# SyncE fetches the table rows of 18 chunks row by row, in place of 18 GpSimd gathers

## What was changed

The chunks of unit 123 and the first six of unit 124 get a place of their own, `side_rows`, where no ring slot is reused. SyncE writes it with one DMA per edge, 71 floats to one partition: from unit 6 to unit 113, in three loops of six turns of six units, it loads 21 or 22 source numbers into registers behind each unit's store and own-row load, and issues as many DMAs. GpSimd skips these 18 gathers in both attention passes, and still makes all of the last pass's. ScalarE's strip copies and TensorE's sums read the chunks from the new place; at unit 124 the copy is in two parts. Ahead of unit 122's strip, ScalarE waits until all 2,304 rows have landed. Three semaphores are shared with earlier loads under new names (those renames are left out here).

```diff
@@ -109,6 +109,13 @@
     ZEROED = (P + LATE * W) // 4
     assert 4 * ZEROED == P + LATE * W and ZEROED <= P
 
+    SIDE, SIDES, SIDE_W = NU - 8, 18, 71
+    SIDE_LOOPS = 3
+    SIDE_TURNS = (NU - RING) // RING // SIDE_LOOPS - (1 if SIDE_LOOPS == 2 else 0)
+    SIDE_STEP = SIDES * P // (SIDE_LOOPS * SIDE_TURNS)
+    assert SIDE_LOOPS * SIDE_TURNS * SIDE_STEP == SIDES * P and P % SIDE_STEP == 0 and GW <= SIDE_W <= HALF
+    assert SIDES <= 2 * G and SIDE_TURNS * SIDE_STEP <= G * D
+
     SPREADS = [0, RING, 36, 68, 100, NU]
 
     def landed(p, c, each, tail, each3=None, tail3=None):
...
@@ -119,13 +126,18 @@
             each, tail = each3, tail3
         return 16 * each * c.q + 16 * (before + (tail if c.at_least(NU - 1) else each))
 
+    def came_aside(p, c, count):
+
+        return sum(count(min(SIDES - G * i, G)) for before in range(2) for i in range(-(-SIDES // G))
+                   if (SIDE + i) % RING == c.s and (before < p or before == p and c.at_least(SIDE + i)))
+
     def first_landed(p, c):
 
-        return landed(p, c, 1, 1, 2, 2)
+        return landed(p, c, 1, 1, 2, 2) - 16 * came_aside(p, c, lambda m: 1)
 
     def rest_landed(p, c):
 
-        return landed(p, c, G - 1, LASTC - 1, G - 2, LASTC - 2)
+        return landed(p, c, G - 1, LASTC - 1, G - 2, LASTC - 2) - 16 * came_aside(p, c, lambda m: m - 1)
 
     def chunks(c):
         return LASTC if c.at_least(NU - 1) else G
...
@@ -262,7 +274,8 @@
         cut3 = [sb_over_x(f"cut3{k}", [P, LONG + 1], BF16) for k in range(2)]
         row_out = [sb_over_x(f"row_out{k}", [W, D]) for k in range(2)]
 
-        sb_over_x("rest_of_x", [P, 1520])
+        side_room = sb_over_x("side_room", [P, SIDES * HALF])
+        sb_over_x("rest_of_x", [P, 1520 - SIDES * HALF])
         rows = sb_over_x("rows", [P, RING * G * 2 * D])
 
 
...
@@ -525,6 +538,20 @@
         rows_g = rows[:, 0:RING * G * HALF].rearrange("p (c w) -> p c w", w=HALF)
         rows_e = rows[:, :].rearrange("p (c w) -> p c w", w=2 * D)
         rows_of = (rows_g, rows_g, rows_e)
+
+
+        side_rows = side_room[:, :].rearrange("p (c w) -> p c w", w=HALF)
+        side_src = logit3[0:SIDE_LOOPS, :, :].rearrange("p c d -> p (c d)").bitcast(I32)[:, 0:SIDE_TURNS * SIDE_STEP]
+        side_in, side_before = (src0_aside0_in, src_aside1_in), (16, 48)
+
+        def beside(c):
+
+            return min(max(SIDES - G * (c.u - SIDE), 0), G) if c.at_least(SIDE) else 0
+
+        def chunk_rows(c, j):
+            if j < beside(c):
+                return side_rows[:, G * (c.u - SIDE) + j, :]
+            return rows_g[:, G * c.s + j, :]
 
         raw_space = x_tab[0:D, XPART - 8:XPART, :].rearrange("p b c -> p (b c)")
         raw_t = [raw_space[:, 4 * P * k:4 * P * k + 4 * P] for k in range(2)]
...
@@ -1035,6 +1062,32 @@
                 else:
                     sp.dma_start(out[bass.ds(at, W), :], row_out[k][:, :]).then_inc(row_stored, 32)
 
+            def fetch_side_rows(p, c, h):
+
+                if SIDE_STEP == P:
+                    k, r0 = c.q - 1, 0
+                else:
+                    k, r0 = c.q - 1 - SIDE_TURNS * h, SIDE_STEP * h
+                t0, t1 = [SIDE_STEP * (c.s + i) // RING for i in range(2)]
+                at = SIDE_STEP * (c.q - 1 - SIDE_TURNS * h)
+                _, nodes = nc.values_load_multi_w_load_instructions(side_src[h:h + 1, bass.ds(at + t0, t1 - t0)],
+                                                                    engines=(mybir.EngineType.SP,))
+                for t, node in zip(range(t0, t1), nodes):
+                    r = r0 + t
+                    sp.dma_start(side_rows[r:r + 1, bass.ds(k, 1), 0:SIDE_W].rearrange("p a w -> p (a w)"),
+                                 tab[p][bass.ds(node, 1), HALF:HALF + SIDE_W]).then_inc(side_in[p], 16)
+
+            def units_aside():
+
+                for u in range(RING):
+                    yield unit(u), None
+                for h in range(SIDE_LOOPS):
+                    with sp.Fori(1 + SIDE_TURNS * h, 1 + SIDE_TURNS * (h + 1)) as q:
+                        for s in range(RING):
+                            yield Unit(q, s), h
+                for u in range(RING * (1 + SIDE_TURNS * SIDE_LOOPS), NU):
+                    yield unit(u), None
+
             for p in range(3):
                 if p == 2:
                     sp.wait_ge(rel_spread, 16 * NU)
...
@@ -1054,7 +1107,7 @@
                 sp.wait_ge(most_ready, NU * p + 1)
                 sp.sem_inc(go, 1)
                 fetch_cuts(p, unit(2))
-                for c in units(sp):
+                for c, h in units_aside() if p < 2 else ((c, None) for c in units(sp)):
                     n = NU * p + c.u
                     if p == 1:
                         run = rel_row[bass.ds(UE * c.u, 1)].offset
...
@@ -1074,10 +1127,21 @@
                         copy_dst()
                         sp.dma_start(end_i[:, :], bass.AP(dst.tensor, (NU - LATE) * UE, [[0, P], [UE, LATE]])).then_inc(end_in, 16)
                         sp.dma_start(src_wide, src[0:UE].partition_broadcast(W)).then_inc(end_in, 16)
+                    if p == 0 and c.below(5) and c.at_least(4):
+                        if SIDE_STEP == P:
+                            asides = src[UE * SIDE:UE * SIDE + SIDES * P].rearrange("(h e) -> h e", h=SIDE_LOOPS)
+                        else:
+                            asides = src[UE * SIDE:UE * SIDE + SIDES * P].rearrange("(k h e) -> h k e", h=SIDE_LOOPS, e=SIDE_STEP)
+                        sp.dma_start(side_src if SIDE_STEP == P else side_src.rearrange("h (k e) -> h k e", e=SIDE_STEP), asides)\
+                            .then_inc(dst_aside_in, 16)
+                    if p == 0 and c.below(RING) and c.at_least(RING - 1):
+                        sp.wait_ge(dst_aside_in, 96 + 16)
                     if not c.below(1):
                         store(p, c.plus(-1))
                         if not c.at_least(NU - RING + 1):
                             fetch_own(p, c.plus(RING - 1))
+                    if h is not None:
+                        fetch_side_rows(p, c, h)
                 store(p, unit(NU - 1))
                 if p < 2:
                     sp.wait_ge(row_stored, 32 * NU * (p + 1))
...
@@ -1117,7 +1181,10 @@
                         pool.wait_ge(share_ready, 4 * (n - RING + 1))
                         pool.wait_ge(own3_ready, c.u - 3)
                     pool.sem_inc(go, 1)
-                    for j in range(chunks(c)):
+                    if p < 2 and beside(c) == G:
+                        pool.wait_ge(sums_ready, n - RING + 2)
+                        pool.sem_inc(go, 1)
+                    for j in range(beside(c) if p < 2 else 0, chunks(c)):
                         if p < 2 and j == G - 1 and not c.below(RING):
                             pool.wait_ge(sums_ready, n - RING + 2)
                             pool.sem_inc(go, 1)
...
@@ -1826,22 +1893,32 @@
 
             def strip_of(p, c):
 
-                n, at = NU * p + c.u, G * c.s
-                a_src = rows_g[:, :, D + 1:GW]
-                act.wait_ge(rows_in[c.s], rest_landed(p, c))
-                act.wait_ge(first_in[c.s], first_landed(p, c))
+                n, at, m = NU * p + c.u, G * c.s, chunks(c)
+                heads_of = slice(D + 1, GW)
+                if beside(c.plus(1)) > beside(c):
+                    act.wait_ge(side_in[p], side_before[p] + 16 * P * SIDES)
+                if beside(c) < m:
+                    act.wait_ge(rows_in[c.s], rest_landed(p, c))
+                if beside(c) == 0:
+                    act.wait_ge(first_in[c.s], first_landed(p, c))
                 if not (p == 0 and c.below(1)):
                     act.wait_ge(strip_used, n)
                 if not c.below(1):
-                    before = G * c.plus(-1).s + G - 1
-                    nc.scalar.activation(strip[:, 0, :], a_src[:, before, :], ACT.Copy).then_inc(strip_ready, 1)
+                    nc.scalar.activation(strip[:, 0, :], chunk_rows(c.plus(-1), G - 1)[:, heads_of], ACT.Copy)\
+                        .then_inc(strip_ready, 1)
                 else:
                     act.sem_inc(strip_ready, 1)
-                m = chunks(c)
-                nc.scalar.activation(strip[:, 1:m + 1, :], a_src[:, at:at + m, :], ACT.Copy).then_inc(strip_ready, 1)
+                b = beside(c)
+                if b > 0:
+                    first = G * (c.u - SIDE)
+                    copied = nc.scalar.activation(strip[:, 1:b + 1, :], side_rows[:, first:first + b, heads_of], ACT.Copy)
+                if b < m:
+                    copied = nc.scalar.activation(strip[:, b + 1:m + 1, :], rows_g[:, at + b:at + m, heads_of], ACT.Copy)
+                copied.then_inc(strip_ready, 1)
                 if not c.at_least(NU - 1):
-                    act.wait_ge(first_in[c.plus(1).s], first_landed(p, c.plus(1)))
-                    nc.scalar.activation(strip[:, G + 1, :], a_src[:, G * c.plus(1).s, :], ACT.Copy)\
```

(38 more changed lines are left out.)

## The program it belongs to

```python
def _gat(x, src, dst, W, att_src, att_dst, bias, n):
    xw = (x @ W).reshape(n, H, D)
    a_src = jnp.einsum('nhc,hc->nh', xw, att_src)
    a_dst = jnp.einsum('nhc,hc->nh', xw, att_dst)
    logits = jax.nn.leaky_relu(a_src[src] + a_dst[dst], NEG_SLOPE)
    m = jax.ops.segment_max(logits, dst, num_segments=n)
    ex = jnp.exp(logits - m[dst])
    s = jax.ops.segment_sum(ex, dst, num_segments=n)
    alpha = ex / (s[dst] + EPS)
    msg = xw[src] * alpha[..., None]
    out = jax.ops.segment_sum(msg, dst, num_segments=n)
    return out.mean(axis=1) + bias
...
h = _gat(x, src, dst, W1, att_src1, att_dst1, b1, n) + (x @ lW1 + lb1)
h = jax.nn.relu(h)
out = _gat(h, src, dst, W2, att_src2, att_dst2, b2, n) + (h @ lW2 + lb2)
...
x = _layernorm(x + _L0_gnn_ref(x, edge_index, ...), axis=-1)
x = _layernorm(x + _L1_gnn_ref(x, ..., src, dst), axis=-1)
```

## Baseline

| | us |
|---|---|
| median of 3 runs | 5930.68 (5928.68 to 5930.68) |
| the profiled execution | 5938.33, its span 5936.2 |
| GpSimd (POOL) busy | 4436.8, 75% of the span |
| TensorE (PE) busy | 3915.2, 66% |
| VectorE (DVE) busy | 3696.4, 62% |
| ScalarE (ACT) busy | 2972.5, 50% |
| share of the chain that ended last | POOL 70%, issue 24%, DVE 2%, PE 2%, DMA 1% |

### Its profile

The page is one execution under the profiler, slowest core; times in us unless marked ns, Lnnn a source line. Parts: engine busy times, 40 slices in busy tenths (PEclk is TensorE's granted clock), DMA queues, the critical chain, the costliest instruction groups (busy, mean ns, idle before and its releaser), DMA issues.

```text
span 5936.2 us, 87092 instructions
## 1 busy us (share of the span) xinstructions
PE 3915.2 (66%) x22163; PEld 3598.6 (61%) x22163; DVE 3696.4 (62%) x9532; ACT 2972.5 (50%) x5706; POOL 4436.8 (75%) x4701
## 2 busy tenths in 40 slices
PE   5655555555555666666666666667777777777776
PEld 5555555555555555555555555567777777777776
DVE  5544444444444655555555555568888888888888
ACT  3333333333333355555555555556666666666665
POOL 6777777777777777777777777767777777777775
PEclk7666556566666666655656555665656566566555
DMA  6322222222222222222222222223333333333332
GB/s 161 85 63 63 63 63 63 62 59 62 63 63 63 64 67 67 67 67 66 66 66 65 64 67 67 67 77 89 87 90 90 90 90 90 89 89 90 90 90 66
DMA packets 329982, 445.96 MB, mean 75 GB/s; under 512 B 139031, under 2 KB 231263, under 8 KB 329321
## 3 DMA queue, kind: packets, MB, share of 16 engines
q0 software_dynamic: 150112, 217.80, 16.1%
q10 hardware_dynamic: 25824, 132.87, 6.8%
q1 hardware_dynamic: 153960, 94.29, 6.1%
HBM read 408.55 MB, written 40.09 MB: 76 GB/s over the span
## 4 chain that ended last, share of the span: by engine, by line
POOL 70%; issue 24%; DVE 2%; PE 2%; DMA 1%; POOLq 1%; ACT 0%; SPq 0%; ACTq 0%; DVEq 0%
POOL rows L1124 70%; PE psum L2363 1%; DVE psum L1375 0%; DVE most L1380 0%; PE psum L2238 0%; DMA x_bias<-in_L_gnn_lb 0%; PE psum L2178 0%; DMA tab<-x_tab 0%; DVE rel_run L1362 0%; DVE psum L1705 0%; DVE psum L1695 0%; DMA w_heads<-in_L_gnn_W 0%; DMA rows<-tab,idx_now 0%; POOLq L1111 0%; PE psum L2250 0%
## 5 line engine op out<-in xcount | busy, mean ns | idle before, releaser
L1124 POOL DMA_INDIRECT rows<-tab,idx_now x4641 | 4381.9, 944 | 1446.4 <-issue 1413.5
L2238 PE MATMUL psum<-share,rows 128*65 128x132 f32 (+10 forms) x6240 | 1167.2, 379 | 0.4 <-DVE share L1440 0.4
L1375 DVE TENSOR_TENSOR_SCAN psum<-cut,psum 48x224 f32<-48x224 bf16 (+3 forms) x524 | 450.2, 882 | 1093.3 <-PE psum L2209 1077.0
L2238 PEld LDWEIGHTS psum<-share,rows 128*65 128x65 f32 x6240 | 1084.3, 222 | 5.5 <-DVE share L1440 0.5
L2209 PE MATMUL psum<-ident,strip 128*48 128x128 f32 (+1 forms) x786 | 208.0, 401 | 1027.5 <-ACT strip L1844 1027.3
L2363 PE MATMUL psum<-own,hot_t 112*128 112x64 f32 x3126 | 641.5, 397 | 318.3 <-DVE mix L1647 316.0
L2363 PEld LDWEIGHTS psum<-own,hot_t 112*128 112x128 f32 x3126 | 619.8, 307 | 343.3 <-issue 247.4
L2209 PEld LDWEIGHTS psum<-ident,strip 128*48 128x48 f32 (+1 forms) x786 | 82.9, 133 | 1112.0 <-issue 1098.8
L2379 PE MATMUL psum<-hot,prob 128*128 128x112 f32 x3120 | 660.3, 405 | 5.1 <-DVE prob L1641 5.1
L2379 PEld LDWEIGHTS psum<-hot,prob 128*128 128x128 f32 x3120 | 641.1, 316 | 5.2 <-DVE prob L1641 5.2
L1822 ACT ACTIVATE hot_t<-away,ones 112x1536 bf16<-112x1536 f32 (+2 forms) x393 | 616.1, 1568 | 12.8
(11 more groups left out here) (280 smaller groups left out, 5627.5 us busy)
## 6 DMA issues: line engine op xcount, KB each, us to landing
rel_t<-rel_row ACTq DMA_DIRECT2D x128, 672.0 KB
rows<-tab,idx_now POOLq DMA_INDIRECT x4641, 2.5
rel_t<-rel_runs ACTq DMA_DIRECT2D x64, 672.0 KB
own<-tab SPq DMA_DIRECT2D x262, 63.0 KB
cut<-cut_row SPq DMA_DIRECT2D x130, 120.2 KB
tab<-row SPq DMA_DIRECT2D x130, 112.0 KB
tab<-row SPq DMA_DIRECT2D x130, 63.0 KB
own<-tab SPq DMA_DIRECT2D x131, 56.0 KB
```

The costliest lines, as they stand in the source:

```text
L1124: nc.gpsimd.indirect_dma_start(rows_of[p][:, G * c.s + j, 0:D] if raw else rows_of[p][:, G * c.s + j, :], None, x if raw else halves[p], b ...
L1375: done = nc.vector.tensor_tensor_scan(running, cuts[:, 0:-1], values, NEG, ALU.add, ALU.max)
L2238: done = nc.tensor.matmul(summed[:, :, LO[j]:HI[j]], rows_g[:, at + j, 0:D + 1], of[:, j, :, 0:SUBS[j]], start=not opened, stop=j == chunk ...
```

## Expected

The prediction took GpSimd's gathers to bound both attention passes; removing 36 brings at most 45.0 us, of which it took 20 us in the first and 5 in the second: 5930.7 - 25 = 5906 us, range 5882 to 5975 us.

## On the chip

Change in run time: +10.3%.

| | before | after |
|---|---|---|
| median | 5933.33 us (8 runs) | 6546.59 us (8 runs) |
| range | 5928.68 to 5936.03 us | 6541.72 to 6554.19 us |
| span of the profiled execution | 5936.2 us | 6545.0 us |
| GpSimd busy | 4436.8 us | 4402.7 us |

The ratio is 1.1034, with a 95% interval of 1.1022 to 1.1046: the kernel is 613 us slower. The forecast was 5906 us.

A forecast was written before the change was run, and what follows sets the result against it.

The forecast's parts named there:

- GpSimd sets the pace of the kernel before at 1.249 us a gather: Both attention passes: each gather takes 0.944 us plus about 0.30 us of issue; twelve make a unit of 15 us.
- what the skip is worth by itself: Both attention passes: 18 gathers fewer in each, 45.0 us at most, of which 25 us were taken as gain.
- a gain of 20 us in the first pass and 5 in the second: Pass ends: ScalarE makes up nearly all of 22.5 us in the first; in the second GpSimd waits for the table.
- ScalarE's extra work there: End of second attention pass: ScalarE also does the late one-hots, so its strips waited only 0 and 0.34 us.
- SyncE's unit in the second pass would be 13.6 us, with little room: SyncE, second attention pass: 4.1 + 8.5 + 1 = 13.6 us stays under the 15 us between two stores.
- 4.1 us of its own issues: SyncE, second attention pass: its own four issues fill 3010.47 to 3014.56, 4.1 us of a unit.
- 8.5 us for 21.3 rows: SyncE's new work: 128 rows in six units, 21.3 a unit, at 0.4 us each, 8.5 us a unit.
- 1 us for loading the source numbers: SyncE, each unit: loading the source numbers into registers takes 1 us.
- The row, 0.40 us estimated: SyncE's one-row DMA: issue 0.23 to 0.25 us, 0.04 us between two; 0.4 us with an address from registers.
- The named way to the other side: SyncE, second pass: at 0.5 us a row, 15.8 us against 15.0 over 108 units; 86 us lost, 5992 us.
- a delay within the unit costs nothing: SyncE's store, cut and own rows: each fetched or written a unit or more ahead of need, so delay costs nothing.

## Review

### Why the prediction was wrong

- **The main cause: SyncE had more to do in a unit than the unit lasts, and became the bottleneck in both attention passes.** The forecast was 5906 us; the kernel went from 5933.3 to 6546.6 us. Its unit took 17.59 us in the first pass and 18.96 us in the second, against 14.97 us of GpSimd's gathers, in 108 units of each pass. With SyncE's row fetches kept and all gathers put back on GpSimd, the kernel still took 6567.8 us; with the gathers skipped and SyncE's fetches replaced by one DMA per pass, it took 5907.8 us, 26.5 us faster than before.
- **That GpSimd sets the pace of the kernel before at 1.249 us a gather, and what the skip is worth by itself: right.** The forecast was a gain of 20 us in the first pass and 5 in the second. With the skip alone the first pass ended 26.9 us sooner (about 23 of them the skip's) and the second took the same time within a microsecond, so the sum was near and the split leaned a little further the same way. As the prediction said, the skip brought little at the end of the second pass: the gain turned into GpSimd's wait of 24.97 us for stored rows (7.98 us before). That ScalarE's extra work there is the reason, as the prediction had it, was not tried by itself.
- **That SyncE's unit in the second pass would be 13.6 us, with little room: wrong, and this is the step that failed.** The prediction summed 4.1 us of its own issues, 8.5 us for 21.3 rows and 1 us for loading the source numbers. Measured, in the same order: about 5.0, 9.9 and 3.6 us, and 0.5 us for the jump back at each turn of six units, together 19.0.
- **The worst-sized term was the register load, 1 us guessed and 3.6 us on average.** The kernel before loads its numbers into SyncE's registers one at a time, so its trace had no row for a load of many, and a value without a row was put in as if it had one. Loads of 21 numbers took 1.6 us when they began at number 0 or 64, and loads of 21 or 22 took 4.4 to 4.8 us when they began at 21, 42, 85 or 106. With the starts moved to multiples of 8 every load took 1.1 to 1.7 us and the kernel 6086.9 us: 460 of the 613 us hung on where the loads began. The Trainium skill, "Runtime: NRT & Kernel Launch", section "Instruction fetch mechanics", puts a register load at about 200 ns a register even in bulk; the page means loads from HBM. These loads read SBUF: the slow ones came to the same size (4.44 us for 21 is 211 ns), the well-placed ones did not (1.59 us for 24 is 66 ns), and the measurement decides.
- **The row, 0.40 us estimated, took 0.46.** Its issue of 0.24 us was read rightly from two DMAs of the prologue (0.23 us for one that moves two rows, 0.25 us for one of one row); the register work for a new address and the gaps took 0.22 us and not 0.16, which is 1.4 us a unit. SyncE's own issues were taken from the start of a store to the end of the cut load. That left out the load of the row number ahead of the next store, 0.45 us, and with the gaps around it about 0.9 us.
- **The named way to the other side was the true one, but priced at a fifth of its surplus.** The prediction let one term grow (0.5 us a row, so 15.8 us a unit and 5992 us), and even that time lay outside its range, which ended at 5975. Three terms were short at once and the jump was missing, and in the first pass, which the prediction did not sum, SyncE was 2.6 us a unit over as well.
- **That a delay within the unit costs nothing: true only while there is a pause.** With 64 rows in six units instead of 128 SyncE still paused in five of six units, and the kernel took 5919.5 us, 15 us faster than before. So the DMAs themselves, 2,304 of them in that run, cost nothing that can be seen.

### What to carry to other kernels

Before work is moved to an idle queue engine, write its unit as a sum of every instruction it will run, register loads and address work included, and compare it with the unit of the engine that sets the pace; a term without a row gets a wide bound. Below the pace such work is free, above it every microsecond over is paid in each unit: half the rows gained 15 us and all of them lost 613. Where SyncE loads many values from SBUF into registers at once, begin each load at a multiple of 8 numbers of 4 bytes, as the fast loads here did.

### What the runs showed of the hardware that was not expected

- A load of numbers from SBUF into SyncE's registers took 1.6 us for 21 numbers of 4 bytes that began at number 0 or 64, 1.59 us for 24 numbers that began at a multiple of 8, and 4.4 to 4.8 us for 21 or 22 that began at 21, 42, 85 or 106. Even starts (42, 106) were slow too; whether a multiple of 4 would do was not tried.
- The jump back at the end of a loop turn of six units left SyncE idle for 2.66 us (the row below, of the changed kernel's chain), so that the cut load followed the group by 3.2 us and not by 0.3 us as inside the turn. Packets of instruction fetches on one of their queues rose from 50 to 258 over the whole kernel; with the same loops but no row fetches in them there were 54, and with half the rows 179. The Trainium skill, "Runtime: NRT & Kernel Launch", section "Instruction fetch mechanics", says that a taken branch outside the fetched pages waits for its target to be fetched; the gap and the packets agree with that, though no run took the gap away by itself. It is 0.5 us a unit here.

```profile
1017.56 2.66 issue
```

- With GpSimd units ahead, the other engines ran eleven units of the first pass 9.0 us apart, far under the 15.0 us that the gathers impose. With all gathers put back it was still 9.5 us over eight units, so the skipped gathers are not the reason.
